# Moving split q and k through DRAM in slot order, and normalising rows on VectorE, in a three-layer transformer kernel

## The chip, the cores and the metric

One core of one Trainium2 chip runs the whole program. The metric is the device time of one execution in microseconds (us). Times of the kernel before: 1785.1 us in the median of three runs, from 1782.61 to 1785.16.

## The reference, cut to what matters

The input is x of shape 4 x 1024 x 128. Three layers follow each other: a transformer block f0 (causal attention and a mixture of four experts), an attention at, and the block f1 with the same weights as f0.

```python
x = x + 0.5 * ffn(layernorm(x))      # f0: causal attention, then experts
x = x + attn(layernorm(x))           # at: full attention with rotary embedding
x = x + 0.5 * ffn(layernorm(x))      # f1: as f0
# in each attention, 16 heads of 8 dimensions:
q, k = rms(h @ wq.T), rms(h @ wk.T)  # normalised per head
y = softmax(q @ k.T * 8 ** -0.5) @ v
```

The change touches the way of q and k from the projection to the score matmul, and the normalisation h.

## The kernel before, in words

**Stages.** The attention of all three layers runs in cycles, one for each layer and batch: 12 cycles, `k` = 0 to 3 for f0, 4 to 7 for at, 8 to 11 for f1. A cycle has four rounds `r` of four heads each (48 rounds). Cycles 0 to 3 run first (`attend(0)`), then the experts of f0, then cycles 4 to 11 (`attend(1)`), then the experts of f1. `end_stage` is a barrier of the four compute engines between these stages.

**A round.** TensorE makes scores (L524), ScalarE takes their exponential (L708), VectorE masks the diagonal blocks of causal layers (L1020, L1023), TensorE multiplies by V (L508), VectorE takes the sums out and divides (L987 to L997). TensorE has the scores of a unit issued ahead of the values of earlier units, in the order of a plan made in Python. A causal round has 12 steps, a full one 16; four steps of each are `turns`, and a turn carries one piece of work for the next cycle.

**The work for the next cycle.** `fills_of` lists it by (round, turn): transpose of the normalised rows ("X"), projections ("Q0", "Q1", "V"), transposes of q and k ("QT", "KT") for both halves `a` of the 1024 tokens. The last, ("KT", k, 1), has the turn (3, 1), in the second half of the last round. Ahead of them GpSimd normalises the rows (`normalise`, L1356), squares q and k (L1369) and scales them (L1378), and copies the layer-normed rows for the residual (`copy_rows`, L1401). VectorE drains the fills; for QT and KT it splits q and k into three bf16 parts, high, middle and low, in `QS` (L925 to L936). For k = 4 the same fills stand in `BESIDE`, beside the experts of f0.

**The operands of a score.** A head has 8 dimensions and 8 slots a dimension, 64 rows. Six slots hold the products of parts that the sum needs, one holds a shift of the exponent. `EQ` and `EK` hold these rows for four heads, in two buffers `par` = r % 2. SyncE fills them with SBUF-to-SBUF copies on its one queue: for each round 24 copies of 32 KB (L393) and four shifts of 4 KB from `SH` (L399).

```python
for r in range(NR):
    k, hg, par = r // HGS, r % HGS, r % 2
    if hg == 0:
        sp.wait_ge(s["qs_ready"], k + 1)      # all of QS of this cycle
    if r >= 2:
        sp.wait_ge(s["s_ready"], plan.last_unit[r - 2, ...] + 1)   # buffer free
    ...   # 24 copies, then (hg == 0) wait for sh_ready, then 4 shifts
```

TensorE waits for `copied` and `shifted` ahead of the first score of a round.

**The shifts.** `maxima` finds the row maxima that the shift needs, inside an `If` that runs its body only where a bound made from the gains is over a limit. On TensorE `maxima(k, units)` first waits for the exponential of the unit just issued (L460), then comes the `If` (L461); it is called right after the fill ("KT", k, 1). For k = 4 it is called at the start of `attend(1)`, after the barrier. VectorE marks `sh_ready` behind its own `If` (L981).

Of the kernel before, what the change touches and what calls it, by code (L numbers as in the profile page):

```python
# [21 lines left out]
P = 128  # L22
B, T, C = 4, 1024, 128
H, D = 16, 8
# [187 lines left out]
def build(nc, x_in, w_attn_in, w_ffn_in, rows_in, gains_in, rope_in, ident_in, out):  # L212
# [3 lines left out]
    with ctx:  # L216
# [37 lines left out]
        SHt = sb("SHt", [P, TB, HGS, HH, 2], BF16)  # L254
# [52 lines left out]
        s = {n: sem(n) for n in SEMS}  # L307
        copied = [sem(f"copied{k}") for k in range(2)]
        shifted = [sem(f"shifted{k}") for k in range(2)]
# [57 lines left out]
        @block.sync  # L367
        def _(sp):
            q0, q1 = FFN_COLS["qkv"]
            sp.dma_start(x_all[:, 0:TB, :], x_in[:, 0:TB, :]).then_inc(x_loaded[0], 16)  # L370
            sp.dma_start(rows[:, :], rows_in).then_inc(loaded, 16)
            sp.dma_start(w_ffn[:, q0:q1], w_ffn_in[:, q0:q1]).then_inc(loaded, 16)
            sp.dma_start(ident[:, :], ident_in).then_inc(loaded, 16)
            sp.dma_start(gains[:, :, :], gains_in).then_inc(loaded, 16)
            for k in range(1, B):
                sp.dma_start(x_all[:, TB * k:TB * (k + 1), :], x_in[:, TB * k:TB * (k + 1), :]).then_inc(x_loaded[k], 16)
            sp.dma_start(rope[:, :, :, :], rope_in).then_inc(weights_loaded, 16)
            sp.dma_start(w_ffn[:, q1:], w_ffn_in[:, q1:]).then_inc(weights_loaded, 16)
            sp.dma_start(w_attn[:, :], w_attn_in).then_inc(weights_loaded, 16)


            sp.wait_ge(cleared, 5)
            for r in range(NR):
                k, hg, par = r // HGS, r % HGS, r % 2
                if hg == 0:
                    sp.wait_ge(s["qs_ready"], k + 1)
                if r >= 2:
                    sp.wait_ge(s["s_ready"], plan.last_unit[r - 2, len(STEPS[causal_of(r - 2)]) - 1] + 1)
                for pair in range(2):
                    c = (HH * hg + 2 * pair) * D  # L390
                    for w, (E_, parts) in enumerate(((EQ, Q_PARTS), (EK, K_PARTS))):
                        for slot, part in enumerate(parts):
                            sp.dma_start(E_[slot:P:SLOTS, par, pair, :], QS[k % 2][c:c + 2 * D, w, part, :]).then_inc(copied[par], 16)  # L393
                if hg == 0:
                    sp.wait_ge(s["sh_ready"], k + 1)
                for pair in range(2):
                    for hh in range(2):
                        a = 2 * (HH * hg + 2 * pair + hh)
                        sp.dma_start(EQ[SLOT * hh + SHIFT:SLOT * hh + SHIFT + 2, par, pair, :],  # L399
                                     SH[k % 2][a:a + 2, :]).then_inc(shifted[par], 16)  # L400

            s1 = ffn_sems[CYCLES - 1]
            for g in range(NG):
                sp.wait_ge(s1["oe_used"], E * (g + 1))
                sp.dma_start(out[:, G * g:G * (g + 1), :], x_all[:, G * g:G * (g + 1), :]).then_inc(stored, 16)
            sp.wait_ge(stored, 16 * NG)

        @block.tensor
        def _(pe):
            over_limit = []  # L410

# [42 lines left out]
            def maxima(k, units):  # L454
# [58 lines left out]
            def scores(u):  # L513
                unit = plan.units[u]
                if unit.after_exp:
                    pe.wait_ge(s["exp_done"], unit.after_exp)
                for r, n, h, j, col, w in unit.pieces:
                    if n == 0 and h == 0:
                        pe.wait_ge(copied[r % 2], 16 * N_COPIES * (r // 2 + 1))
                        pe.wait_ge(shifted[r % 2], 16 * N_SHIFTS * (r // 2 + 1))  # L520
                    c, i, off, _ = STEPS[causal_of(r)][n]
                    pair, hh = h // 2, h % 2
                    rows_of = slice(SLOT * hh, SLOT * (hh + 1))
                    ins = nc.tensor.matmul(PS[:, unit.bank + j, col:col + w], EK[rows_of, r % 2, pair, i * P:(i + 1) * P],  # L524
                                           EQ[rows_of, r % 2, pair, c * GW + off:(c + 1) * GW], start=True, stop=True)
                ins.then_inc(s["s_ready"], 1)

            def attend(run):
                first, end = plan.run_units[run]
                for u in range(first, end):  # L530
# [3 lines left out]
                    for r, n, h, *_ in plan.units[u].pieces:  # L534
# [6 lines left out]
                        if what and what[0] == "KT" and what[2] == 1:  # L541
                            maxima(what[1], u + 1)

            def experts(k):
# [91 lines left out]
            maxima(0, 0)  # L636
# [4 lines left out]
            maxima(B, plan.run_units[0][1])  # L641
# [142 lines left out]
        def _(dve):  # L784
# [17 lines left out]
            marks = {"rows_ready": 0, "ri_ready": 0, "qs_ready": 0, "sh_ready": 0}  # L802
# [65 lines left out]

            def reduce_half(k, a):
# [31 lines left out]
            def drain(what):  # L901
# [15 lines left out]
                elif kind in ("QT", "KT"):  # L917
# [3 lines left out]
                    if k >= 2:  # L921
                        for par in range(2):
                            dve.wait_ge(copied[par], 16 * N_COPIES * HGS * (k - 1) // 2)
                    if w == 1 and ffn:
                        v.tensor_scalar(part[HI], bank, gain_k[:, :], None, ALU.mult).then_inc(s["split_step"], 1)  # L925
                        dve.wait_ge(s["split_step"], 3 * m + 1)
                        v.scalar_tensor_tensor(rest[:, :], bank, gain_k[:, :], part[HI], ALU.mult,
                                               ALU.subtract).then_inc(s["t_free"], 1)
                    else:
                        v.tensor_copy(part[HI], bank).then_inc(s["split_step"], 1)  # L930
                        dve.wait_ge(s["split_step"], 3 * m + 1)
# [3 lines left out]
                    dve.wait_ge(s["split_step"], 3 * m + 2)  # L935
                    v.tensor_tensor(part[LO], rest[:, :], part[MID], ALU.subtract).then_inc(s["split_step"], 1)  # L936
                    if w == 1 and a == 1:
                        dve.wait_ge(s["split_step"], 3 * m + 3)
                        mark("qs_ready")
# [9 lines left out]
            def maxima(k):  # L949
                m, done = maxima_of(k)  # L950
                causal = LAYERS[k // B][1]
                with dve.If(over_limit[0 if causal else 1]):
                    by_group = nq[:, :, :].rearrange("p t (w g c) -> p t w g c", w=2, g=HGS)
                    with dve.Fori(0, HGS) as hg:
                        for h in range(HH):
# [16 lines left out]
                            parts = SHt[:, :, bass.ds(hg, 1), h, :].rearrange("p t g k -> p (t g) k")  # L972
# [5 lines left out]
                    dve.wait_ge(m["sh_turned"], done // H + 1)  # L978
                    v.tensor_copy(SH[k % 2][:, :], PS[0:2 * H, 0:2, :].bitcast(BF16)[:, 0, :]).then_inc(m["sh_copied"], 1)
# [70 lines left out]
            def work(cycle, r, turn):  # L1050
# [4 lines left out]
                if what and what[0] == "W":  # L1055
                    for par in range(2):
                        dve.wait_ge(copied[par], 16 * N_COPIES * HGS * (cycle + 1) // 2)
# [61 lines left out]
            def experts(k):  # L1119
# [95 lines left out]
                def beside(g, place):  # L1215
                    if first_layer and (g, place) in BESIDE:
                        drain((BESIDE[g, place][:-1], B, int(BESIDE[g, place][-1])))

# [7 lines left out]
                for g in range(NG):  # L1226
# [30 lines left out]
                    if first_layer and g in (3, 5):  # L1257
                        rows_2(B + (3, 5).index(g))
                    add_expert(g, par, 2)
# [18 lines left out]
            rows_3(0)  # L1278
            drain(("X", 0, 0))
            drain(("Q0", 0, 0))  # L1280
# [51 lines left out]
            rows_2(1)  # L1332
            rows_3(1)
# [5 lines left out]
            maxima(B)  # L1339
# [5 lines left out]
        def _(pool):  # L1345
            rows_made = 0

            def normalise(k, a):

                if a == 0:  # L1350
                    pool.wait_ge(s["rows_ready"], k + 1)
                if a or k:
                    pool.wait_ge(s["t_ready"], fill_index["X", k - (a == 0), 1 - a] + 1)
                tiles = range(TB * (k % B) + G * a, TB * (k % B) + G * (a + 1))
                for j, t in enumerate(tiles):
                    ins = nc.gpsimd.tensor_scalar(hn[:, j, :], x_all[:, t, :], cl["mean"][:, t, :], cl["hr"][:, t, :],  # L1356
                                                  ALU.subtract, ALU.mult)
                ins.then_inc(s["hn_ready"], 1)
# [37 lines left out]
            def copy_rows(k):  # L1396

                if not LAYERS[k // B][1]:
                    return
                for t in range(TB * (k % B), TB * (k % B) + TB):  # L1400
                    nc.gpsimd.tensor_scalar(h0_all[:, t, :], x_all[:, t, :], cl["rstd"][:, t, :], cl["nmr"][:, t, :],  # L1401
                                            ALU.mult, ALU.add)

            def project(k):
                normalise(k, 0)
                normalise(k, 1)
                squares(k, 0)
                scale(k, 0)
                squares(k, 1)
                scale(k, 1)  # L1410
                copy_rows(k)
# [6 lines left out]
            normalise(0, 0)  # L1418
            normalise(0, 1)
            squares(0, 0)  # L1420
            scale(0, 0)
            squares(0, 1)
            scale(0, 1)
# [7 lines left out]
            copy_rows(0)  # L1431
# [58 lines left out]
```

## Time and profile before

| what | value |
|---|---|
| median of three runs | 1785.1 us |
| the profiled execution | 1784.74 us |
| its span, first to last instruction | 1783.0 us |
| mean granted TensorE clock | 0.939 of full speed |
| TensorE busy | 1509.7 us (85%) |
| ScalarE busy | 1276.1 us (72%) |
| VectorE busy | 820.5 us (46%) |
| GpSimd busy | 300.0 us (17%) |
| DMA traffic | 47.47 MB |

The span is 1.7 us shorter than the time of the same execution. The stages lie in the span as follows: start to 69 us, cycles 0 to 3 from there to about 435, experts of f0 to about 668, cycles 4 to 11 from 680 to about 1568, experts of f1 to the end. A busy share is a mean over these stages; what a change is worth is read in its stage, from the waits.

### The profile page before, as it was taken

How to read it: one execution, taken by the hardware profiler on the slowest of the kernel's cores; microseconds unless marked ns; L12 is line 12 of the kernel's file. 1: busy time of each engine (PE TensorE's matmuls, PEld its weight loads, DVE VectorE, ACT ScalarE, POOL GpSimd, SP SyncE). 2: the span in 40 equal slices, each digit the busy share in tenths (PEclk: the TensorE clock that was granted, in tenths of full speed). 3: DMA queues.
4: the chain of work that ended last, by engine and by line, in shares of the span. 5: the costliest groups of instructions: out<-in, count | busy, mean ns of one | idle time of the engine just before them, and what ended most of it. 6: DMA issues, size and time to landing. Idle time of an engine off the chain costs nothing.

```text
span 1783.0 us, 28029 instructions
## 1 busy us (share of the span) xinstructions
PE 1509.7 (85%) x10368; PEld 545.1 (31%) x10368; DVE 820.5 (46%) x2142; ACT 1276.1 (72%) x1420; POOL 300.0 (17%) x429
## 2 busy tenths in 40 slices
PE   3486869687999986989999989989787777889999
PEld 2121212112666551212212211212222221156666
DVE  5464645444465760241342341335746463444544
ACT  0386868696565446989989989988677777855654
POOL 6131212100001221221221211202122220000000
PEclk8698989898999998999999999999998898989999
DMA  2111111120000001101101101101111112100000
GB/s 101 38 38 36 40 30 40 27 45 9 1 1 1 1 10 28 33 18 30 31 20 31 26 20 32 24 20 44 30 39 28 42 27 45 27 1 13 13 12 12
DMA packets 40538, 47.47 MB, mean 27 GB/s; under 512 B 19504, under 2 KB 19760, under 8 KB 40240
## 3 DMA queue, kind: packets, MB, share of 16 engines
q1 hardware_dynamic: 40368, 45.21, 10.7%
q8 instruction: 105, 1.72, 0.4%
q14 instruction: 65, 0.53, 0.1%
HBM read 4.51 MB, written 2.10 MB: 4 GB/s over the span
## 4 chain that ended last, share of the span: by engine, by line
PE 56%; SPq 14%; DVE 10%; ACT 9%; issue 8%; DMA 2%; POOL 1%; ACTq 0%; DVEq 0%; POOLq 0%
PE PS L508 18%; PE PS L579 14%; SPq L393 13%; PE PS L524 11%; ACT probs L708 8%; PE PS L591 5%; PE PS L427 3%; DVE oT L987 2%; SPq L399 1%; DVE probs L1023 1%; PE PS L432 1%; DMA EQ<-SH 1%; DVE QS L936 1%; PE PS L563 1%; PE PS L422 1%
## 5 line engine op out<-in xcount | busy, mean ns | idle before, releaser
L708 ACT ACTIVATE probs<-PS 128x1024 f32<-128x1024 f32 (+3 forms) x982 | 1025.6, 1134 | 244.0 <-PE PS L524 238.8
L508 PE MATMUL PS<-probs,V 128*9 128x512 f32 (+3 forms) x5120 | 616.2, 553 | 76.1 <-DVE probs L1023 34.4
L524 PE MATMUL PS<-EQ,EK 64*128 64x512 bf16 (+3 forms) x2560 | 421.5, 365 | 148.7 <-DMA EQ<-SH 93.2
L524 PEld LDWEIGHTS PS<-EQ,EK 64*128 64x128 bf16 x2560 | 98.9, 95 | 659.1 <-ACT probs L708 397.6
L742 ACT ACTIVATE probs<-PS 128x512 f32<-128x512 f32 x208 | 122.0, 597 | 148.0 <-PE PS L579 147.4
L1020 DVE TENSOR_TENSOR probs<-probs,seen 128x512 f32<-128x512 f32 (+1 forms) x148 | 91.6, 630 | 231.2 <-ACT probs L708 231.2
L1356 POOL TENSOR_SCALAR hn<-x_all,mean,hr 128x128 f32<-128x128 f32 x96 | 79.3, 839 | 640.0 <-DVE marked L810 258.1
L987 DVE STREAM_TRANSPOSE oT<-PS 128x512 f32<-128x512 f32 x96 | 68.8, 717 | 243.2 <-PE PS L508 243.2
L508 PEld LDWEIGHTS PS<-probs,V 128*9 128x9 f32 x5120 | 79.0, 89 | 292.2 <-issue 208.8
L579 PE MATMUL PS<-probs,w_ffn 128*128 128x512 f32 x320 | 147.4, 600 | 0.0
L579 PE MATMUL PS<-QS,w_ffn 128*128 128x512 f32 x288 | 140.7, 617 | 0.0
L591 PE MATMUL PS<-w_ffn,probs 128*128 128x96 f32 x1024 | 119.9, 275 | 0.0
L591 PEld LDWEIGHTS PS<-w_ffn,probs 128*128 128x128 f32 x1024 | 117.6, 192 | 1.6 <-issue 1.4
L1378 POOL TENSOR_TENSOR nq<-nq,ri 128x256 f32<-128x256 f32 x96 | 62.1, 678 | 329.7 <-DVE marked L810 329.7
L653 ACT ACT_TABLE_LOAD x78 | 100.1, 1283 | 23.1 <-DVE lm L1144 21.2
L1023 DVE TENSOR_TENSOR probs<-probs,seen 128x512 f32<-128x512 f32 x128 | 87.9, 687 | 9.7 <-ACT probs L708 9.7
L1167 DVE SCALAR_TENSOR_TENSOR x_all<-PS,w,x_all 128x96 f32<-128x96 f32 x256 | 63.4, 310 | 63.0 <-PE PS L591 61.7
L1369 POOL TENSOR_TENSOR turn_a<-nq 128x256 f32<-128x256 f32 x96 | 60.9, 667 | 145.6 <-DVE nq L911 144.9
L579 PEld LDWEIGHTS PS<-probs,w_ffn 128*128 128x128 f32 x320 | 59.7, 192 | 68.3 <-issue 63.7
L911 DVE COPY nq<-PS 128x512 f32<-128x512 f32 x48 | 33.1, 691 | 87.5 <-PE PS L427 87.4
L579 PEld LDWEIGHTS PS<-QS,w_ffn 128*128 128x128 f32 x288 | 54.5, 198 | 58.6 <-issue 55.9
L908 DVE COPY hnT<-PS 128x512 f32<-128x512 f32 x24 | 16.6, 690 | 77.0 <-PE PS L422 77.0
(124 smaller groups left out, 974.3 us busy)
## 6 DMA issues: line engine op xcount, KB each, us to landing
EQ<-QS SPq DMA_DIRECT2D x576, 32.0 KB, 2.0
EK<-QS SPq DMA_DIRECT2D x576, 32.0 KB, 2.0
EQ<-SH SPq DMA_DIRECT2D x192, 4.0 KB
x_all<-x_in SPq DMA_DIRECT2D x4, 512.0 KB, 7.0
x_out<-x_all SPq DMA_DIRECT2D x8, 256.0 KB, 2.3
w_ffn<-w_ffn_in SPq DMA_DIRECT2D x1, 1794.0 KB, 10.5
w_attn<-w_attn_in SPq DMA_DIRECT2D x1, 256.0 KB, 10.4
w_ffn<-w_ffn_in SPq DMA_DIRECT2D x1, 192.0 KB, 3.2
```

Source lines behind the costliest of these rows:

```text
L393: sp.dma_start(E_[slot:P:SLOTS, par, pair, :], QS[k % 2][c:c + 2 * D, w, part, :]).then_inc(copied[par], 16)
L508: ins = nc.tensor.matmul(O_sums[BLOCK * h:BLOCK * h + D + 1, off:GW], V[:, k % 2, i, HH * (r % HGS) + h, :], probs[:, slot, col:col + GW - ...
L524: ins = nc.tensor.matmul(PS[:, unit.bank + j, col:col + w], EK[rows_of, r % 2, pair, i * P:(i + 1) * P], EQ[rows_of, r % 2, pair, c * GW + ...
L579: ins = nc.tensor.matmul(PS[:, u % H_RING, :], w_ffn[:, a:a + P], rhs, start=(k == 0), stop=(k == halves - 1))
L591: ins = nc.tensor.matmul(PS[:, 3 + e % OE_RING, j * OUTC:(j + 1) * OUTC], hid[source][:, k, j * P:(j + 1) * P], wffn(f"down{e}", k, MASKED ...
L653: act.preload_act_table_set(name)
L708: nc.scalar.activation(probs[:, unit.slot:unit.slot + unit.banks, 0:unit.width], PS[:, unit.bank:unit.bank + unit.banks, 0:unit.width], AC ...
L742: nc.scalar.activation(hid[name][:, half, :], PS[:, u % H_RING, :], ACT.Silu if name == "w1" else ACT.Gelu).then_inc(s["hid_act"], 1)
L987: v.transpose(oT[:, c, :], O_sums).then_inc(s["o_turned"], 1)
L1020: ins = v.tensor_tensor(block, block, seen[:, :].unsqueeze(1).broadcast_to([P, block.shape[1], P]), ALU.min)
L1023: ins = v.tensor_tensor(block, block, seen[:, :].unsqueeze(1).unsqueeze(1).broadcast_to([P, 2, 2, P]), ALU.min)
L1356: ins = nc.gpsimd.tensor_scalar(hn[:, j, :], x_all[:, t, :], cl["mean"][:, t, :], cl["hr"][:, t, :], ALU.subtract, ALU.mult)
```

## The change

Split q and k no longer go from `QS` to `EQ` and `EK` directly. Two DRAM tensors `q_rows` and `k_rows` (2 x 128 x 7 x 1024 bf16) hold for each dimension of each head its seven slots in order. For each cycle SyncE writes 12 times from `QS` (three runs of equal or consecutive parts for each half `a` and each of q and k, with a source of stride zero where a part is repeated) and twice from `SH`, waits for all of these, and then reads four times a round: 56 rows of two pairs of heads for each of two halves of `EQ` and of `EK`. The slots that hold constants are written once at the start. `qs_ready` is now counted for each half of q and k, so that the writes of a half start when it is there. The wait of TensorE ahead of the `If` moves into its body. For k = 4 both sides of `maxima` move from the start of `attend(1)` to the place (7, 1) beside the experts. `normalise` and `copy_rows` move from GpSimd to VectorE, at the turns (0, 0), (0, 2) and (0, 3), (1, 1), and beside the groups 3 and 4 of the experts.

```diff
-SLOTS = 8
-Q_PARTS = (LO, MID, HI, HI, HI, MID)
-K_PARTS = (HI, HI, HI, MID, LO, MID)
+Q_RUNS = ((0, 1, LO, 1), (1, 3, MID, 1), (3, 6, HI, 1))
+K_RUNS = ((0, 1, HI, 1), (1, 3, HI, 2), (3, 6, HI, 3))
-N_COPIES = 2 * 2 * len(Q_PARTS)
-N_SHIFTS = 4
+SLOTS = 7
+N_READS = 4
+WRITES = 4 * 3 + 2
...
-            for r in range(NR):
+            for k in range(2):
+                sp.dma_start(q_rows[k, :, SHIFT, :], EQ[:, 0, 0, :]).then_inc(constant, 16)
+                sp.dma_start(k_rows[k, :, SHIFT, :], EK[:, 0, 0, :]).then_inc(constant, 16)
+
+            def write(k, a, w):
+                sp.wait_ge(s["qs_ready"], 4 * k + 2 * a + w + 1)
+                if a == 0 and w == 0 and k >= 2:
+                    for par in range(2):
+                        sp.wait_ge(copied[par], 16 * N_READS * HGS * (k - 1) // 2)
+                of = (q_rows, k_rows)[w]
+                tokens = slice(a * GW, (a + 1) * GW)
+                for lo, hi, part, parts in (Q_RUNS, K_RUNS)[w]:
+                    source = QS[k % 2][:, w, part:part + parts, tokens]
+                    if parts < hi - lo:
+                        source = source.broadcast_to([P, hi - lo, GW])
+                    sp.dma_start(of[k % 2, :, lo:hi, tokens], source).then_inc(written, 16)
+
+            def read(r, w):
                 k, hg, par = r // HGS, r % HGS, r % 2
...
+                E_, of = ((EQ, q_rows), (EK, k_rows))[w]
+                heads = of[k % 2, :, :, :].rearrange("(g p h d) s t -> g h p (d s) t", g=HGS, p=2, h=2)
+                for hh in range(2):
+                    sp.dma_start(E_[SLOT * hh:SLOT * hh + D * SLOTS, par, :, :],
+                                 heads[hg, hh, :, :, :].rearrange("p r t -> r p t")).then_inc(copied[par], 16)
+
+            for k in range(CYCLES):
+                for a in range(2):
+                    for w in range(2):
+                        write(k, a, w)
+                sp.wait_ge(s["sh_ready"], k + 1)
+                if k == 0:
+                    sp.wait_ge(constant, 16 * 4)
+                shifts = q_rows[k % 2, :, SHIFT, :].rearrange("(h d) t -> h d t", d=D)
+                for part in range(2):
+                    sp.dma_start(shifts[:, part, :], SH[k % 2][H * part:H * (part + 1), :]).then_inc(written, 16)
+                sp.wait_ge(written, 16 * WRITES * (k + 1))
+                for r in range(HGS * k, HGS * (k + 1)):
+                    if r >= 2:
+                        sp.wait_ge(s["s_ready"], plan.last_unit[r - 2, len(STEPS[causal_of(r - 2)]) - 1] + 1)
+                    for w in range(2):
+                        read(r, w)
...
-                if units:
-                    pe.wait_ge(s["exp_done"], units)
                 with pe.If(over_limit[0 if causal else 1]):
+                    for signal, value in read:
+                        pe.wait_ge(signal, value)
...
+                    if k == B - 1 and (g, place) == max(BESIDE):
+                        maxima(B, (s["hid_act"], g * N_ACT + taken[12][1]), (s["hid_dve"], (g + 1) * N_DVE),
+                               (s["oe_used"], g * E), (t_free, fill_index["KT", B, 1] + 1))
...
-            maxima(B, plan.run_units[0][1])
             attend(1)
...
+            def normalise(k, a):
+                if a or k:
+                    dve.wait_ge(s["t_ready"], fill_index["X", k - (a == 0), 1 - a] + 1)
+                if a == 0:
+                    settle()
+                    dve.wait_ge(s["rows_ready"], k + 1)
+                for j, t in enumerate(range(TB * (k % B) + G * a, TB * (k % B) + G * (a + 1))):
+                    ins = v.tensor_scalar(hn[:, j, :], x_all[:, t, :], cl["mean"][:, t, :], cl["hr"][:, t, :],
+                                          ALU.subtract, ALU.mult)
+                ins.then_inc(s["hn_ready"], 1)
...
+                    if (r, turn) == (0, 0):
+                        normalise(k, 0)
+                    if (r, turn) == (0, 2):
+                        normalise(k, 1)
+                    if (r, turn) == (0, 3):
+                        copy_rows(k, 0)
+                    if (r, turn) == (1, 1):
+                        copy_rows(k, 1)
```

## Rows read from the trace of the kernel before

**Rows 1.** The page: the chain that ended last, by engine.
```profile
PE 56%; SPq 14%; DVE 10%; ACT 9%; issue 8%; DMA 2%; POOL 1%; ACTq 0%; DVEq 0%; POOLq 0%
```
**Rows 2.** Waits of PE, whole span: total us, times, longest us.
```profile
PE PS L524 <- issue: 37.4, 9, 5.1
PE PS L508 <- DVE probs L1023: 34.4, 26, 1.7
```
**Rows 3.** Waits of PE, 55 to 440 us (cycles 0 to 3).
```profile
PE PS L524 <- DMA EQ<-SH: 52.0, 7, 27.8
```
**Rows 4.** Waits of PE, 1250 to 1575 us (cycles 8 to 11).
```profile
PE PS L524 <- DMA EQ<-SH: 27.1, 5, 8.4
```
**Rows 5.** Timeline of SP's queue: start, duration, instructions.
```profile
143.43 4.79 SPq L393 DMA_DIRECT2D EQ<-QS  x6
...
160.21 2.45 SPq L399 DMA_DIRECT2D EQ<-SH  x4
...
1372.67 4.56 SPq L393 DMA_DIRECT2D EQ<-QS  x6
```
**Rows 6.** Timeline of PE, cycle 0 into cycle 1; in brackets the idle time before.
```profile
68.83 1.47 PE L524 MATMUL PS<-EQ,EK 64*128 64x512 bf16 x8 [27.83 <-DMA EQ<-SH]
...
139.86 0.66 PE L441 MATMUL PS<-ident,nq 128*128 128x128 f32 x4
144.42 0.40 PE L524 MATMUL PS<-EQ,EK 64*128 64x128 bf16 x4 [3.91 <-issue]
...
156.74 0.83 PE L508 MATMUL PS<-probs,V 128*9 128x384 f32 x8
163.89 1.04 PE L524 MATMUL PS<-EQ,EK 64*128 64x512 bf16 x4 [6.32 <-DMA EQ<-SH]
```
**Rows 7.** Timeline of PE, cycle 9 into cycle 10.
```profile
1383.78 0.83 PE L508 MATMUL PS<-probs,V 128*9 128x384 f32 x8
1393.00 1.04 PE L524 MATMUL PS<-EQ,EK 64*128 64x512 bf16 x4 [8.39 <-DMA EQ<-SH]
```
**Rows 8.** Busy times in a stretch, then granted clock, DMA share, GB/s.
```profile
164.00:170.00 6.00, 5.61 (x32) 0.77 (x29) 1.39 (x3) 4.13 (x5) 0.00 (x0) 0.59 0.23 52
```
**Rows 9.** Timeline of ACT at the fill KT of cycle 1.
```profile
139.97 1.02 ACT L708 ACTIVATE probs<-PS 128x1024 f32<-128x1024 f32 x1 [1.55 <-PE PS L524]
```
**Rows 10.** Timeline of POOL at the start.
```profile
12.36 3.13 POOL L1356 TENSOR_SCALAR hn<-x_all,mean,hr 128x128 f32<-128x128 f32 x4 [2.01 <-DVE nmr L865]
```
**Rows 11.** Timeline of DVE at the start.
```profile
46.90 0.69 DVE L936 TENSOR_TENSOR QS<-rest,QS 128x512 bf16<-128x512 f32 x1
...
51.78 0.06 DVE L810 MEMSET marked<- 128x1 f32 x1
```
**Rows 12.** Timeline of all engines, from the experts of f0 into cycle 4.
```profile
658.83 0.69 DVE L936 TENSOR_TENSOR QS<-rest,QS 128x512 bf16<-128x512 f32 x1
...
660.23 5.49 PE L591 MATMUL PS<-w_ffn,probs 128*128 128x96 f32 x48
...
668.36 0.06 DVE L810 MEMSET marked<- 128x1 f32 x1 [0.70 <-DVEq L332]
...
679.88 1.46 PE L524 MATMUL PS<-EQ,EK 64*128 64x512 bf16 x6 [14.16 <-DMA EQ<-SH]
```
**Rows 13.** Timeline of SP's queue at the start: issues of the weight loads.
```profile
0.80 0.39 SPq L370 DMA_DIRECT2D x_all<-x_in  x1
...
5.04 1.85 SPq L378 DMA_DIRECT2D w_ffn<-w_ffn_in  x1
6.94 0.65 SPq L379 DMA_DIRECT2D w_attn<-w_attn_in  x1
```
**Rows 14.** The page's DMA issues: count, KB each, median us to landing.
```profile
w_attn<-w_attn_in SPq DMA_DIRECT2D x1, 256.0 KB, 10.4
```
**Rows 15.** The line L405, the stores of 256 KB to DRAM.
```profile
DMA to landing us min/median/max: 2.0/2.3/4.4
```
**Rows 16.** Groups by line: busy us, mean ns.
```profile
L875 DVE TENSOR_SCALAR var<-red 128x128 f32<-128x128 f32 x24 | 5.4, 227 | 0.8
```

More of the change, by code:

```diff
@@ L307, in build @@
         s = {n: sem(n) for n in SEMS}
+        constant = sem("constant")
+        written = sem("written")
         copied = [sem(f"copied{k}") for k in range(2)]
-        shifted = [sem(f"shifted{k}") for k in range(2)]
         ffn_sems = {B - 1: {n: sem(f"f0_{n}") for n in FFN_SEMS}, CYCLES - 1: {n: sem(f"f1_{n}") for n in FFN_SEMS}}
@@ L410, in _ @@
             over_limit = []
+            t_free = s["t_free"]
             def fill(what):
@@ L541, in attend @@
                         if what and what[0] == "KT" and what[2] == 1:
-                            maxima(what[1], u + 1)
+                            maxima(what[1], (s["exp_done"], u + 1))
             def experts(k):
@@ L867, in rows_3, with copy_rows @@
                 marks["rows_ready"] += 1
+            def normalise(k, a):
[8 more added lines that the diff above has]
+                ins.then_inc(s["hn_ready"], 1)
+            def copy_rows(k, a):
+                if not LAYERS[k // B][1]:
+                    return
+                for t in range(TB * (k % B) + G * a, TB * (k % B) + G * (a + 1)):
+                    step(v.tensor_scalar(h0_all[:, t, :], x_all[:, t, :], cl["rstd"][:, t, :], cl["nmr"][:, t, :],
+                                         ALU.mult, ALU.add))
             def reduce_half(k, a):
@@ L934, in drain @@
                     v.tensor_copy(part[MID], rest[:, :]).then_inc(s["split_step"], 1)
[L935 to L939, printed above, removed]
+                    dve.wait_ge(s["split_step"], 2 * m + 2)
+                    v.tensor_tensor(part[LO], rest[:, :], part[MID], ALU.subtract).then_inc(s["qs_ready"], 1)
                 elif kind == "Y":
@@ L1055, in work @@
                 if what and what[0] == "W":
-                    for par in range(2):
-                        dve.wait_ge(copied[par], 16 * N_COPIES * HGS * (cycle + 1) // 2)
+                    dve.wait_ge(written, 16 * WRITES * (cycle + 1))
                     turn_outputs(cycle - B + 1, 0, 0, ffn_sems[cycle]["yT_ready"])
@@ L1217, in beside @@
                         drain((BESIDE[g, place][:-1], B, int(BESIDE[g, place][-1])))
+                    if first_layer and (g, place) == max(BESIDE):
+                        maxima(B)
                 def turned(g):
@@ L1258, in experts @@
                         rows_2(B + (3, 5).index(g))
+                    if first_layer and g in (3, 4):
+                        normalise(B, g - 3)
                     add_expert(g, par, 2)
@@ L1332, in _ @@
             rows_2(1)
+            for a in range(2):
+                copy_rows(0, a)
             rows_3(1)
@@ L1346, in _ @@
             rows_made = 0
[L1348 to L1358, printed above, removed]
             def squares(k, a):
@@ L1394, in scale @@
                 ins.then_inc(s["nq_ready"], 1)
[L1396 to L1402, printed above, removed]
-            def project(k):
[L1405 to L1411, printed above, removed]
+            def project(k):
+                for a in range(2):
+                    squares(k, a)
+                    scale(k, a)
             nc.gpsimd.memset(EK[:, :, :, :], 1.0).then_inc(cleared, 1)
```

54 lines of the change are left out of this document (17 added, 37 removed).

## The prediction

> **What bounds the kernel now.** I read the page first, for the chain of waits: 14% of the span is the issuing of SyncE's queue [rows 1], which moves data and computes nothing. Then TensorE's waits: in cycles 0 to 3 it waits 52.0 us in 7 waits for the last shift copy into EQ [rows 3], in cycles 8 to 11 27.1 us in 5 [rows 4], and once 14.16 us after the experts of f0 [rows 12]. These make all of that wait in the span. Then the queue's timeline around one handover of cycles, 143 to 164 us. When the last half of k is split, SyncE starts 28 issues at 143.43 and ends at 162.66, 0.69 us each; the data is there at 163.9 and TensorE has stood still since 157.57 [rows 5, 6]. So the handover is bound by the count of issues. Within a cycle the copies of a round run beside the round before it: 28 issues of 0.69 are 19.2 us, and the causal rounds with projections are just longer than that. In cycles 5 to 8 no such wait shows: their handovers come out of full rounds, 16 steps instead of 12.
>
> A second stall shows in TensorE's timeline, 3.91 us of "issue" right behind the last KT transposes (139.86 + 0.66 to 144.42) [rows 6], nine such waits, 37.4 us in all [rows 2]. It has two parts: until the exponential of the unit just issued ends (139.97 + 1.02 = 140.99, so 0.47 us) [rows 9], and 3.43 us for the `If` whose body is jumped over.
>
> I call t0 the end of the last split of k: 143.4 for cycle 1.
>
> **The change, part by part.**
>
> *Handover.* Behind t0 there are now 3 writes, 2 shift writes, a wait for all writes, and 4 reads. An issue costs between 0.39 us (x_all) and 1.85 us (the largest load) [rows 13]; the copies of before take 0.8 [rows 5] and w_attn 0.65 [rows 13]. I take 0.65, as one issue is one instruction whatever it moves. The writes are 768 KB for each half of q or k (128 rows x 6 slots x 1 KB), the reads 896 KB a round (4 x 112 rows x 2 KB). Rate: the loads at the start, 4400 KB by their shapes, begin at 0.80 us [rows 13] and the last lands 10.4 us behind its issue at 6.94 + 0.65, at 18.0 [rows 13, 14]: 4.51 MB in 17.2 us, 262 GB/s. Stores of 256 KB to DRAM land in 2.0 to 4.4 us, 2.3 in the median [rows 15]; taking the least as the fixed part, the slowest leaves 2.4 us for 256 KB, 109 GB/s, and the median 0.3 us, far above 262. I take 262, the row with the most bytes, and keep 109 as the slow end. Chain: the two shift writes are issued by t0 + 3.3 and land 2.0 later, at t0 + 5.3; the 768 KB of k, 3.0 us at 262 GB/s, are in by then too (the half of q before it is some 5 us older). Then a first read issue of 0.65, about 1.3 us until data flows (the fixed 2.0 less its own issue), and 3.5 us for 896 KB: t0 + 10.7.
>
> TensorE runs dry at t0 + 14.2 in cycle 0 (157.57) [rows 6] and at t0 + 12.0 in the tightest case, cycle 9 (1383.78 + 0.83 against 1372.6) [rows 5, 7]. So by the sum these waits go: in f0 three of about 6.3 us at handovers and the rest of the 24.2 us (52.0 less the first 27.83) in cycle 3, where rounds without projections are shorter than 28 issues; in f1 all 27.1. Together 24.2 + 27.1 = 51.3 us. What is late next is ScalarE, 4.13 us busy in 6 even behind a stall [rows 8]; it is not full.
>
> *Clock.* For 6 us behind such a stall TensorE runs at 0.59 of full clock, 1.2 instead of 2.4 GHz for most of it, with 5.61 us busy [rows 8]: 5.61 x 0.41 = 2.3 us lost. Six handovers: 13.8 us. If the stall stays, this stays.
>
> *Start.* GpSimd's four normalisations take 3.13 us at 12.36, and all wait for them [rows 10]; on VectorE four of a 128x128 tensor_scalar with constants take 4 x 0.227 = 0.9 [rows 16]. So t0 moves from 47.6 [rows 11] to 45.4. Here `sh_ready` binds: 51.78 [rows 11] less 2.2 is 49.6, plus 1.3 for two issues, 2.0 to land, 0.65 + 1.3 + 3.5 for the read: 58.4. The first score was at 68.83 [rows 6]: 10.4 us gained.
>
> *From the experts of f0 into cycle 4.* The `If` of k = 4 now stands among the experts, where TensorE is the bound: 3.4 us, and 2.3 us of slow clock behind it if that is as behind a handover. TensorE's last product ended at 660.23 + 5.49 = 665.7, and the barrier was passed by 668.3 [rows 12]; both come 5.7 us later, the barrier at 674.0. The reads are there at t0 + 10.7 = 659.5 + 10.7 = 670.2 [rows 12], so the barrier binds: 679.88 less 674.0 is 5.9 gained.
>
> *The wait into the body.* 0.5 us at ten calls: 5 us. The jump stays.
>
> *Normalising on VectorE.* 96 + 64 instructions of 0.227 us, 36 us in all, on an engine that is 46% busy. Nothing costs it if they lie beside ScalarE's and TensorE's work; all of it, 36 us, if each delays a mask that TensorE waits for. TensorE waits 34.4 us for masks already, 26 times, 1.7 us at most [rows 2]. The new work comes in groups of four, 0.9 us, half of the longest of these waits, and most of its turns carry only a drain. So I take 5 us, near the low end; what GpSimd no longer does was off the path but for the start.
>
> *DRAM constants.* Four writes of 256 KB once, as soon as GpSimd has cleared EQ and EK; the first read waits for them, but they are issued long before q and k exist, so 1.05 MB, 4.0 us at 262 GB/s, lie beside the first projections: nothing. Without that cover, 4 us.
>
> Sum: 51.3 + 13.8 + 10.4 + 5.9 + 5.0 - 5.0 = 81.4 us gained. From the profiled execution's 1784.7 us, which is 0.4 below the median of the three runs, this gives 1703.3.
>
> **A rule beside a row.** The `If` costs TensorE 3.43 us between the exponential's end and the next score, while SyncE's queue issues nothing until 143.43 [rows 5, 6, 9]; taken as it is, it stays and costs the sum nothing. The Trainium skill, "Runtime: NRT & Kernel Launch", section "Instruction fetch mechanics", says that a taken branch to outside the pages held makes a DMA fetch before the engine can go on. The trace agrees so far as the stall is there. That rule speaks against the change: the fetch would now meet the writes of q's last half, and if that doubled it the time were that of rival 2, 1737 instead of 1703.
>
> **Rivals.**
> 1. *The way through DRAM is slow* (the other side). Every read waits for writes to DRAM. With the chain x us longer the start loses x, cycle 4 x - 3.8 (674.0 - 670.2), four handovers x - 3.0 each (14.2 - 0.5 - 10.7, TensorE coming 0.5 earlier), two x - 0.8, and the 13.8 us of slow clock come back: 8x - 3.6. The 81.4 us are gone at x = 10.6, when 768 + 896 KB, 1.70 MB, take 17.1 us instead of 6.5: 100 GB/s. At 109 GB/s, the slowest store [rows 15], x = 9.1 and the time 1703 + 69 = 1772; at 80 GB/s, x = 14.8 and 1703 + 115 = 1818. For it: the store of 4.4 us. Against it: the median store and the loads.
> 2. *The jump gets dearer.* The writes of q's last half are under way as TensorE jumps. Were each stall doubled by it, ten times 3.4 us: 1737. For it: the place in time. Against it: nothing in this trace shows the two together.
> 3. *VectorE becomes the bound in causal cycles.* All 36 us instead of 5, 31 more: 1734. For it: the mask waits that exist. Against it: its busy share, and GpSimd's idleness at the turn (0, 0).
> 4. *Half the slack is gone.* Issues of 1.85 us for the larger transfers, or a rate of some 150 GB/s (11.4 us instead of 6.5): x = 5, 8 x 5 - 3.6 = 36: 1740. For it: 1.85 us is in the trace. Against it: that load moves 1.8 MB, and the issues of 32 KB and of 512 KB are alike, 0.80 and 0.39 [rows 5, 13].
>
> **How the numbers follow.** Forecast 0.58, 1703.3 us, own range 1688 to 1718: 15 up if VectorE costs 20 instead of 5; 15 down if it costs nothing and the eight rounds of cycles 3 and 11, paced by SyncE now, gain 1.2 us each beyond their waits. Rival 4 0.13, rival 2 0.12, rival 3 0.10, rival 1 0.07, of which 0.04 beyond the point where it decides. The range takes in rivals 2 to 4 and a little below the own range, 1686 to 1742; rival 1 and the far ends, under 2 in 10, are left out. A difference under 0.2%, 3.6 us, can't be told from none. Faster 0.94, same 0.02, slower 0.04.
>
> **What the profile would show.** Right: no row "waits for DMA" over 1 us at the starts of cycles 1 to 3 and 9 to 11; a first score near 58 us; SyncE's part of the chain under 3%; the 3.4 us "issue" waits still there, one of them now among the experts; granted clock near 1.00 in the first 6 us of a cycle; rows of about 0.23 us for the normalisation on VectorE. Wrong: landing times of the writes or reads above 6 us; issues well over 0.65 us; TensorE's wait for the masks above 50 us; "issue" waits of 5 us and more.

## The result, and the profile after

The changed kernel takes 1685.6 us (median of 4 runs, 1683.29 to 1687.08) beside 1784.1 us before (4 runs, 1782.61 to 1785.16): a ratio of 0.9447, 95% interval 0.9431 to 0.9464. It gains 98.5 us where 81.4 were forecast, and the median lies 0.4 us under the low end of the range. The profiled execution spans 1683.3 us, 99.7 less than before, so the traces can be set against each other stage by stage.

From the page of the kernel after: the busy times, the chain that ended last (answering [rows 1]) and three of the DMA issues (count, KB each, median us to landing, where the profile has one).
```profile
PE 1490.2 (89%) x10368; PEld 543.7 (32%) x10368; DVE 864.7 (51%) x2290; ACT 1274.0 (76%) x1420; POOL 180.2 (11%) x269
...
PE 60%; DVE 14%; ACT 13%; issue 9%; DMA 2%; POOL 1%; SPq 1%; DVEq 0%; ACTq 0%; POOLq 0%
...
EQ<-q_rows SPq DMA_DIRECT2D x96, 224.0 KB
...
q_rows<-QS SPq DMA_DIRECT2D x24, 384.0 KB, 2.9
...
q_rows<-QS SPq DMA_DIRECT2D x24, 128.0 KB, 1.8
```
SyncE's queue fell from 14% of the chain to 1%. TensorE's waits over the whole span answer to [rows 2] (total us, times, longest us):
```profile
PE PS L534 <- DVE probs L1068: 34.4, 26, 1.7
PE PS L549 <- DMA EK<-k_rows: 29.0, 4, 21.9
...
PE PS L549 <- issue: 20.8, 8, 2.8
```
Of the 29.0 us of DMA waits, 21.9 are the first score of all, which no earlier round can cover, and 5.4 the first score behind the experts. What is left is 1.7 us at the starts of cycles 10 (0.5) and 11 (1.2). The 52.0 us of [rows 3] are down to that first wait and the 27.1 of [rows 4] to the 1.7. The waits for masks are what they were, to the tenth. The "issue" waits fell from 37.4 to 20.8, of which the prediction had allowed for 5.0.

TensorE's timeline of the kernel after, answering to [rows 6]: the first score, the last KT transposes of cycle 1, the score behind the jump, and cycle 1's first score.
```profile
61.54 1.46 PE L549 MATMUL PS<-EQ,EK 64*128 64x512 bf16 x8 [21.93 <-DMA EK<-k_rows]
...
132.63 0.66 PE L467 MATMUL PS<-ident,nq 128*128 128x128 f32 x4
136.12 0.39 PE L549 MATMUL PS<-EQ,EK 64*128 64x128 bf16 x4 [2.84 <-issue]
...
149.32 0.39 PE L549 MATMUL PS<-EQ,EK 64*128 64x512 bf16 x2
```
The last row has no bracket: cycle 1 begins without a wait, 13.3 us behind the last split of k (136.05), where TensorE had stood still for 6.32 us. The six microseconds from there on answer to [rows 8] (busy time of PE, PEld, DVE, ACT, POOL, then the granted clock):
```profile
149.00:155.00 6.00, 5.09 (x48) 1.00 (x40) 2.98 (x8) 6.00 (x9) 0.00 (x0) 1.00 0.62 153
```
The clock is 1.00 instead of 0.59, and ScalarE is full. SyncE's queue of the kernel after, at the same handover ([rows 5]): three writes of k, two of the shift, four reads.
```profile
136.08 2.63 SPq L400 DMA_DIRECT2D k_rows<-QS  x3
138.76 1.08 SPq L419 DMA_DIRECT2D q_rows<-SH  x2
141.50 0.77 SPq L407 DMA_DIRECT2D EQ<-q_rows  x2
142.32 2.06 SPq L407 DMA_DIRECT2D EK<-k_rows  x2
```

By stages, from the starts of the same instruction in both traces, with the sum's terms sorted into them (the wait's 5.0 us as 0.5 a call; VectorE's 5 us belong to no single stage):

| stage | before, us | after, us | gained | forecast |
|---|---|---|---|---|
| up to the first score | 68.83 | 61.54 | 7.3 | 10.4 |
| cycles 0 to 3 | 367.45 | 336.69 | 30.8 | 32.6 |
| experts of f0, up to cycle 4's first score | 243.60 | 231.85 | 11.8 | 5.9 |
| cycles 4 to 7 | 522.76 | 507.99 | 14.8 | 2.0 |
| cycles 8 to 11 | 366.82 | 331.72 | 35.1 | 35.5 |
| experts of f1, end | 213.54 | 213.51 | 0.0 | 0.0 |
| VectorE's normalising | | | | -5.0 |

Cycles 4 to 7 have no handover wait in either trace, and they gained most beyond the forecast. In the kernel before, the jump of one of them looks like this on TensorE and then on ScalarE:
```profile
785.77 0.66 PE L441 MATMUL PS<-ident,nq 128*128 128x128 f32 x4
790.35 1.03 PE L524 MATMUL PS<-EQ,EK 64*128 64x512 bf16 x3 [3.93 <-issue]
```
```profile
791.42 1.45 ACT L708 ACTIVATE probs<-PS 128x1536 f32<-128x1536 f32 x1 [4.47 <-PE PS L524]
```
In the kernel after, the same place on TensorE and then on ScalarE:
```profile
736.64 0.66 PE L467 MATMUL PS<-ident,nq 128*128 128x128 f32 x4
738.73 0.60 PE L549 MATMUL PS<-EQ,EK 64*128 64x512 bf16 x3 [1.43 <-ACT probs L735]
```
```profile
732.25 5.57 ACT L735 ACTIVATE probs<-PS 128x1536 f32<-128x1536 f32 x4
739.36 2.96 ACT L735 ACTIVATE probs<-PS 128x1536 f32<-128x1536 f32 x2 [1.54 <-PE PS L549]
```
Before, TensorE first waited at the `If` until ScalarE had finished all it had (786.95), and then jumped, with ScalarE empty. After, the jump begins while ScalarE still works off four units, until 737.82. The row puts TensorE's 1.43 us down to ScalarE because it finished within them, but the last 0.9 are still the jump; ScalarE stands 1.54 us instead of 4.47.

What a jump waits for is in the trace. Loads of instructions stand in the profile as a kind of their own (packets, MB, share of the DMA engines); those of q8 are 16 KB each, and TensorE's, as experiment 4 will show. During the stall behind cycle 1's KT transposes one of them moves, first in the kernel before (141 to 144.4 us) and then in the changed one (133.3 to 136.2, where the writes are under way on q1):
```profile
q8 instruction: 1, 0.02, 1.7%
```
```profile
q1 hardware_dynamic: 400, 0.39, 39.3%
q8 instruction: 1, 0.02, 2.0%
```
It starts at 142.02 and at 133.70, and TensorE is back 2.40 and 2.43 us later. All nine stalls of each kernel have such a load, and TensorE is back 2.4 to 2.9 us behind its start. Before, the load starts 0.9 to 1.5 us behind the end of ScalarE's work; after, from 1.1 us ahead to 0.4 us behind the end of the transposes. That is what the wait's place changes.

The clock shows the stalls too. Six microseconds behind the first and last such jumps of the kernel before (cycles 5 and 8; the times are in the rows):
```profile
790.00:796.00 6.00, 5.62 (x30) 0.73 (x31) 0.26 (x3) 3.44 (x3) 3.13 (x4) 0.72 0.20 43
...
1180.00:1186.00 6.00, 6.00 (x26) 0.66 (x25) 1.12 (x7) 2.90 (x2) 0.00 (x0) 0.50 0.20 44
```
and of the kernel after:
```profile
739.00:745.00 6.00, 5.97 (x47) 0.91 (x44) 1.39 (x7) 5.52 (x4) 0.00 (x0) 1.00 0.45 146
...
1117.00:1123.00 6.00, 5.83 (x36) 0.88 (x36) 3.13 (x11) 4.14 (x3) 0.00 (x0) 1.00 0.46 149
```

### The profile page after: what moved, and what is told of

It reads as the page before. It is cut to its first block, busy times and chain, and to the rows that moved or that the text cites. A ratio compares the mean times of both kernels' runs of the same rounds, so it can differ in the third digit from the quotient of the medians.

```text
span 1683.3 us, 27027 instructions
## 1 busy us (share of the span) xinstructions
PE 1490.2 (89%) x10368; PEld 543.7 (32%) x10368; DVE 864.7 (51%) x2290; ACT 1274.0 (76%) x1420; POOL 180.2 (11%) x269
## 4 chain that ended last, share of the span: by engine, by line
PE 60%; DVE 14%; ACT 13%; issue 9%; DMA 2%; POOL 1%; SPq 1%; DVEq 0%; ACTq 0%; POOLq 0%
PE PS L534 19%; PE PS L604 15%; ACT probs L735 12%; PE PS L549 12%; PE PS L616 6%; PE PS L453 3%; DVE oT L1032 2%; DVE probs L1068 2%; PE PS L458 1%; DVE QS L982 1%; DVE probs L1065 1%; DMA EK<-k_rows 1%; DVE red L920 1%; PE PS L588 1%; DVE QS L980 1%
## 5 line engine op out<-in xcount | busy, mean ns | idle before, releaser
L534 PE MATMUL PS<-probs,V 128*9 128x512 f32 (+3 forms) x5120 | 602.7, 540 | 72.9 <-DVE probs L1068 34.4
L549 PE MATMUL PS<-EQ,EK 64*128 64x512 bf16 (+3 forms) x2560 | 417.1, 358 | 74.4 <-DMA EK<-k_rows 29.0
L1416 POOL TENSOR_TENSOR turn_a<-nq 128x256 f32<-128x256 f32 x96 | 58.4, 638 | 814.8 <-DVE nq L958 814.1
L467 PE MATMUL PS<-ident,nq 128*128 128x128 f32 x192 | 33.0, 300 | 14.9 <-POOL nq L1425 10.0
```

Of the source, the lines that this page charges most:

```text
L534: ins = nc.tensor.matmul(O_sums[BLOCK * h:BLOCK * h + D + 1, off:GW], V[:, k % 2, i, HH * (r % HGS) + h, :], probs[:, slot, col:col + GW - ...
```

## Experiments

Ratios are against the kernel before on the same chip, with 95% intervals; 98.5 us is the gain to be divided. Where two variants are set against each other their medians are subtracted.

**1. Kernel before, the wait alone moved into the body.**
```
-                if units:
-                    pe.wait_ge(s["exp_done"], units)
                 with pe.If(over_limit[0 if causal else 1]):
+                    if units:
+                        pe.wait_ge(s["exp_done"], units)
```


> The kernel before with one edit: TensorE's wait for the last exponential moves into the body of the If, which is not run. Theory 1 (the jump itself is hidden behind work already issued, once no wait stands ahead of it): cycles 4 to 7 gain 3 to 4 us each, as ScalarE no longer runs dry; in causal cycles the gain is swallowed, since the 28 issues behind the last split of k bind the handover as before. Together 12 to 16 us faster, about 1770 us, and the issue waits in cycles 4 to 7 under 2 us. Theory 2 (the prediction's: only the time until the exponential ends goes, 0.5 us at each call, and the jump stays): 2 to 5 us faster, 1780 us, issue waits of 3.4 us in cycles 4 to 7.

1775.29 us, 0.9951 (0.9938 to 0.9965): 8.6 us gained. TensorE's waits in this kernel:
```profile
PE PS L524 <- DMA EQ<-SH: 109.0, 16, 27.7
...
PE PS L524 <- issue: 12.9, 6, 2.5
```
At the ten jumps of the attention stages TensorE now stands 16.6 us instead of 38.2 ("issue", and three remainders of 0.97 to 1.41 us that the rows put down to ScalarE, as above; one such of 0.81 before), and the handover waits rose by 15.8 (93.2 in 13 waits, to 109.0 in 16): 5.8 are left, and the span of the profiled execution is 6.8 us shorter. So the wait's place is worth 2.2 us a call and not 0.5, but with 28 issues a round most of it is waited away at the next handover, in attention cycles too, which had no such wait before. Neither theory's time came out: the first had not seen that.

**2. Changed kernel, the wait put back ahead of the `If`** (at the ten calls that have the choice).
```
-                with pe.If(over_limit[0 if causal else 1]):
-                    for signal, value in read:
-                        pe.wait_ge(signal, value)
+                for signal, value in read:      # for k != B
+                    pe.wait_ge(signal, value)
+                with pe.If(over_limit[0 if causal else 1]):
```


> The changed kernel with the wait for the exponential put back ahead of the If at the ten calls in the attention stages (the call among the experts stays as changed). Theory 1: cycles 4 to 7 lose 12 to 15 us and the causal cycles about 1 us and a little clock each: 1702 to 1708 us. Theory 2: 5 us, 1690.

1707.94 us, 0.9586 (0.9553 to 0.9620): 22.3 us lost. TensorE's waits in this kernel:
```profile
PE PS L553 <- issue: 37.8, 9, 4.9
```
The "issue" waits are back at their old total, 17.0 above the changed kernel's. Two of them, on TensorE's timeline, in a causal cycle and in an attention cycle:
```profile
136.44 0.40 PE L553 MATMUL PS<-EQ,EK 64*128 64x128 bf16 x4 [4.09 <-issue]
...
744.99 1.03 PE L553 MATMUL PS<-EQ,EK 64*128 64x512 bf16 x3 [4.23 <-issue]
```
and six microseconds behind the second (columns as above):
```profile
745.00:751.00 6.00, 6.00 (x26) 0.66 (x28) 0.00 (x0) 2.90 (x2) 0.00 (x0) 0.50 0.46 134
```
The low clock is back as well. From cycle 4's first score to the start of f1's experts this execution needs 18.8 us more than the changed kernel (862.1 against 843.3).

**3. Changed kernel, GpSimd normalises again** (`normalise` and `copy_rows` back in its `project`, their calls taken out of VectorE's turns).
```
-                    if (r, turn) == (0, 0):
-                        normalise(k, 0)
...
+                normalise(k, 0)      # gpsimd, project(k)
+                normalise(k, 1)
```


> The changed kernel with the normalisation and the copies of rows back on GpSimd, all else as changed. If VectorE pays nothing for them (TensorE's waits for masks were 34.4 us before and after): 2 to 5 us slower, from the start and the experts of f0, 1688 to 1691 us. By the prediction's term of 5 us for VectorE, less the 2.2 us of the start: 3 us faster, 1683.

1690.67 us, 0.9480 (0.9447 to 0.9513): 5.1 us slower. The intervals overlap a little, the runs (1688.06 to 1690.89 against 1683.29 to 1687.08) don't. The mask waits, 34.4 us with the work on VectorE, are 34.7 us without it. So VectorE pays nothing that shows, and the move is a small gain: of the 5.5 us between the spans 3.2 lie in the experts of f0, where the last split comes 1.8 us earlier with the move.

**4. Changed kernel, a body of a quarter of the length.**
```
-                    with pe.Fori(0, HGS) as hg:
-                        for h in range(HH):
-                            n = done + HH * hg + h
+                    with pe.Fori(0, H) as head:
+                        for n in [done + head]:
```


> The changed kernel with the body of TensorE's If written as one loop over 16 heads instead of a loop over 4 groups with 4 heads written out: about a quarter of the instructions to jump over, the same computation. If the stall is the fetch of a far jump target: the 2.8 us issue waits in causal cycles shrink to under 1 us, and with the slow clock behind them 2 to 4 us go in each of 6 to 7 causal cycles: 1660 to 1673 us. If the stall is the branch itself, whatever its distance: no change, 1684 to 1687.

1672.29 us, 0.9379 (0.9348 to 0.9410): 13.3 us gained. No "issue" wait for scores is left. The page of this kernel counts fewer loads of instructions, where that of the changed kernel has 105; only TensorE's instructions differ:
```profile
q8 instruction: 89, 1.46, 0.4%
```
Something else comes instead of the stalls (TensorE's waits in this kernel):
```profile
PE PS L548 <- DMA EK<-k_rows: 40.3, 7, 20.7
```
Without the jump TensorE reaches the handover earlier and now waits there for the reads, 1.98 to 3.90 us in five handovers, one of them on its timeline:
```profile
146.97 0.72 PE L548 MATMUL PS<-EQ,EK 64*128 64x512 bf16 x4 [2.15 <-DMA EK<-k_rows]
```
So the time came out as expected, but not its place: cycles 0 to 3 last 0.4 us longer than in the changed kernel, and cycles 4 to 7 are 8.7 us shorter. (The profiled execution took 1678.39 us, 6.1 above the median, so its rows show only a part of the gain.)

**5. Changed kernel, cycle 4's maxima back behind the barrier**, on both engines.
```
-                    if k == B - 1 and (g, place) == max(BESIDE):
-                        maxima(B, ...)
...
             end_stage(pe, 2)
+            maxima(B)
```


> The changed kernel with both calls of maxima for k = 4 back at the start of the second attention stage, behind the barrier. Theory 1 (a jump costs TensorE nothing where work lies issued ahead of it, as among the experts): sh_ready comes 8 us later, at the barrier, and the shift writes, their wait and the reads (11 us in the changed kernel from mark to first score) all stand behind it: about 7 us slower, 1691 to 1694 us. Theory 2 (the prediction's: the jump costs 5.7 us among the experts): those 5.7 come back, and it is about 1 us slower, 1686 to 1688.

1691.96 us, 0.9486 (0.9469 to 0.9503): 6.4 us lost. Cycle 4's first score in this kernel, and then in the changed one:
```profile
636.33 1.46 PE L549 MATMUL PS<-EQ,EK 64*128 64x512 bf16 x6 [12.28 <-DMA EK<-k_rows]
```
```profile
615.28 0.60 PE L467 MATMUL PS<-ident,nq 128*128 128x128 f32 x4
615.71 1.92 PE L616 MATMUL PS<-w_ffn,probs 128*128 128x96 f32 x16
...
630.08 1.46 PE L549 MATMUL PS<-EQ,EK 64*128 64x512 bf16 x6 [5.36 <-DMA EK<-k_rows]
```
Among the experts the jump behind the transposes at 615.28 shows no idle time at all, where the prediction charged 3.4 us and a slow clock: its load of instructions starts at 613.15, 2.7 us ahead of their end. What the early place gives is `sh_ready`: SyncE's shift writes go out at 620.20 in the changed kernel and, behind VectorE's barrier, at 626.78 here:
```profile
626.78 1.50 SPq L419 DMA_DIRECT2D q_rows<-SH  x2
```
The first score is 6.25 us later, as they are 6.58.

**6. Changed kernel, twice the issues for the same bytes:** each write of 128 partitions as two of 64, each read one pair of heads at a time.
```
-                    sp.dma_start(of[k % 2, :, lo:hi, tokens], source).then_inc(written, 16)
+                    for c in range(0, C, C // 2):
+                        sp.dma_start(of[k % 2, c:c + C // 2, lo:hi, tokens], source[c:c + C // 2, :, :]) ...
```


> The changed kernel with every write split in two halves of the partitions and every read in its two pairs of heads: 24 writes a cycle and 8 reads a round for the same bytes in the same pieces. At 0.37 to 0.45 us an issue the chain behind the last split of k grows by 7 issues, about 3 us. If the count of issues still sets the handover: the start and cycle 4 lose 3 us each, the two tight handovers 3 to 4 with some slow clock, the others little: 8 to 20 us slower, 1694 to 1706. If bytes set it: no change, 1684 to 1688.

1706.24 us, 0.9567 (0.9550 to 0.9585): 20.6 us lost, with 42.3 us of DMA waits instead of 29.0. On SyncE's queue the last half of k takes 4.80 us to issue, where three writes took 2.63:
```profile
138.42 4.80 SPq L401 DMA_DIRECT2D k_rows<-QS  x6
```
At the starts of cycles 10 and 11 the last split is 14.0 and 14.2 us ahead of the first score instead of 11.4 and 11.7. So the count of issues still tells in the handover; that each transfer is also half as large was not tried apart. (The profiled execution took 1701.13 us, 5.1 below the median.)

**7. The way through DRAM alone:** edits 2, 3 and 5 together.


> The way through DRAM alone: the changed kernel with normalisation on GpSimd, the wait ahead of the If, and maxima for k = 4 behind the barrier, all as before. If the parts add, 22 us for the wait and 5 for the normalisation as measured, and 7 for maxima by theory 1: about 1720 us. If the wait costs more when handovers are short (alone in the kernel before it was worth 8.6 us): between 1705 and 1715.

1719.0 us, 0.9632 (0.9612 to 0.9651): 65.1 us below the kernel before on its chip. With 22.3 for the wait, 5.1 for the normalising and 6.4 for the maxima that makes 98.9, against 98.5 measured: the parts add up.

**8. Edit 4, and VectorE's constants of the start made earlier** (the block from `dve.wait_ge(lower_made, 2)` on stands ahead of `reduce_half(0, 1)`).


> The changed kernel with the short body of the If and with VectorE's constants (the gains, their bound, the scaled expert weights, loading the limit) made in the idle time ahead of the first split of q instead of behind the last split of k. sh_ready then comes about 0.6 instead of 4 us behind the last split at the start, and the first score 3 us earlier: 1667 to 1671 us against 1672.3 with the short body alone. If something else sets the first score (the writes of the last half of k): no change, 1671 to 1674.

1670.15 us, 0.9366 (0.9348 to 0.9385), the first score at 57.99, 1.9 us earlier than in edit 4 and not 3. The gain over edit 4, 2.1 us, is within the intervals.

**9. Edit 8, and the first round of a cycle reads its tokens in halves:** tokens 0 to 511 are read as soon as the first half of q and k is split, their shifts straight from SH, so that behind the last split only the second half is left; it is waited for at step 4.
```
+                sp.wait_ge(written[0], 16 * WRITES[0] * (k + 1))
+                for w in range(2):
+                    read(first, w, 0, GW, early)
+                for w in range(2):
+                    write(k, 1, w)
...
+                for w in range(2):
+                    read(first, w, GW, T, copied[first % 2])
```


> On top of the short body and the early constants: the first round of each cycle reads the first 512 tokens of q and k as soon as their writes are in, half a round before the last split of k, and gets the shifts of these tokens straight from SBUF; the other 512 tokens are read behind the last split and are needed only from the fifth step of the round. If the handover waits that came back with the short body (3.2 us each in f0, 5.2 in f1, with slow clock behind them) are the chain behind the last split: they go, and 15 to 25 us with them, start included: 1645 to 1656 us. If they are transfer rate, shared with the writes: they stay in part, 1660 to 1668.

1653.06 us (1651.97 to 1654.1), 0.9264 (0.9248 to 0.9281): 17.1 us below edit 8, and the fastest kernel here. Of the DMA waits one is left, the first of all (TensorE's waits in this kernel):
```profile
PE PS L570 <- DMA EQ<-SH: 16.3, 1, 16.3
```

**10. Kernel before, edits 1 and 4 together.**


> The kernel before, its 28 copies a round as they were, with the wait in the body of the If and the short body. If the 28 issues behind the last split bind every causal handover, what the jump gives back is waited away at the next handover: within 4 us of the 1775.3 us that the wait in the body alone gave. If the jump is on the path by itself: 13 us less than that, as in the changed kernel, about 1762.

1766.58 us, 0.9902 (0.9884 to 0.9920): 8.7 us below edit 1. TensorE's waits in this kernel:
```profile
PE PS L523 <- DMA EQ<-SH: 117.3, 18, 26.5
```
No stall of a jump is left, and the handover waits are 8.3 us longer than in edit 1. The outcome is between what the theories said. Of the 9.9 us between the two spans 6.0 lie in ten handovers (cycles 1 to 7 and 9 to 11): from the last split to the first score they take 19.45 us in the mean instead of 20.05. The issues are as many, and go faster.

## Why the prediction fell short

**The handovers: right.** The 51.3 us of waits in cycles 0 to 3 and 8 to 11 went, but for 1.7. The chain from the last split to the first score was put at 10.7 us; at the starts of cycles 10 and 11, where TensorE did wait, it measures 11.3 (1298.4 to 1309.74) and 11.7 (1383.7 to 1395.36). Reads and writes are issued in 0.40 and 0.44 to 0.45 us in the median, below the 0.65 taken. The writes were in at t0 + 5.2 and 5.3, as put; from the first read's issue to the score it took 6.2 and 6.4 us, where 5.45 were put. So the chain was 0.6 to 1.0 us longer; rival 4 needed 5, rival 1 10.6. (The sum counted the last load's issue twice, as the time to landing starts with it: the rate by its rows is 273 GB/s and not 262, which makes the chain put 0.1 us shorter.)

**The clock at the handovers: it recovered,** 1.00 instead of 0.59 [rows 8]. Its 13.8 us weren't measured by themselves. ScalarE is full in that window after the change, so part of them may not reach the end: cycles 0 to 3 gained 1.8 us less than forecast although the wait's place, next, was worth 4.4 there (344.6 us from the first score to the first expert in experiment 2, 340.2 in the changed kernel) and not 1.5.

**"The wait into the body. 0.5 us at ten calls: 5 us. The jump stays." This step failed.** It is worth 22.3 us (experiment 2). The prediction cut the stall of [rows 6] into 0.47 us of waiting and 3.43 of jump and took away the first piece alone. But the two pieces do not stay as they are when one goes. The wait ahead of the `If` held the jump, and the load of its target, until TensorE and ScalarE had run out of work. With the wait behind it, the load starts while matmuls and exponentials already issued still run. In the causal cycles, whose units are short, 2.5 to 2.8 us of about 4 remain.

In cycles 4 to 7 ScalarE is the bound: it is busy for 474 us in both kernels, of 522.8 and 508.0. Its waits there for scores, before and after (total us, times, longest us):
```profile
ACT probs L708 <- PE PS L524: 61.8, 40, 18.7
...
ACT probs L735 <- PE PS L549: 38.2, 38, 9.9
```
The longest is the start of the stage; without it 43.1 and 28.3 are left, and the difference, 14.8 us, is all that the stage gained. At the four jumps ScalarE stood 15.4 us before (4.47, 1.16, 4.94, 4.80) and 5.7 after (1.54, 0.28, 1.96, 1.91): 9.7 us. The other 5 lie in the ten microseconds behind these jumps (9.0 before, 4.0 after). There the clock was 0.50 to 0.76 before, and after one of four windows shows 0.72; the prediction counted the clock only at handovers. What the clock alone took is not shown: at the second of the jumps no load stands, but a little later TensorE stood another 1.71 us (918.72 to 920.43), behind a load that starts at 917.98.

**The `If` among the experts: the same mistake, other place.** 5.7 us charged, nothing found; putting it back behind the barrier costs 6.4 (experiment 5). Without them the reads bind and not the barrier: by the prediction's own terms that is 9.7 us (679.88 less 670.2) and not 5.9. The last split came 3.0 us earlier in the stage than before, of which experiment 3 takes back 1.8, and the chain took 11.6 us (618.5 to 630.08) and not 10.7: together the 11.8 that the stage gained.

**VectorE: 5 us charged, none paid.** The rows that show it (busy us and mean ns behind the bar):
```profile
L904 DVE TENSOR_SCALAR hn<-x_all,mean,hr 128x128 f32<-128x128 f32 x96 | 26.4, 338 | 0.6 <-DVEq L334 0.3
```
One takes 338 ns, not 227, and still no mask came later. Rival 3 falls with experiment 3.

**The start: 3.1 us short.** The first score came at 61.54, not 58.4: `sh_ready` at 50.62 instead of 49.6, two issues of shift writes took 2.26 us instead of 1.3, and from their end to the score it was 8.6 us, where 7.45 were put.

**Rival 2, the jump dearer beside the writes: no.** In the six causal cycles of the changed kernel 225 to 283 KB of writes move while the instructions are loaded, and in the kernel before none. The load takes 0.88 to 1.01 us with them and 0.88 to 1.39 without, and TensorE is back 2.40 to 2.50 us behind its start with them and 2.39 to 2.93 without. The Trainium skill, "Runtime: NRT & Kernel Launch", section "Instruction fetch mechanics", says that a taken branch out of the window that is held stops the engine until the target is fetched. The trace agrees: a load of 16 KB of instructions stands in each of the nine stalls, and experiment 4, with 89 loads instead of 105, has none of these stalls.

**What stays open.** It is open why the same issues take 0.6 us less a handover with the short body in the kernel before (experiment 10), which is most of what edit 4 gains there.

**The sum.** Against the forecast the stages of the table stand at -3.1, -1.8, +5.9, +12.8 and -0.4, and VectorE's 5.0 were not paid: 18.4 us more than the 81.4 in the span of the profiled execution, 17.1 in the medians. The two stages that carry it, +5.9 and +12.8, are those in which a jump was mispriced; in the first, 3.0 us are the earlier split.

## What to carry to other kernels

A wait that stands ahead of a branch is not priced by its own length: it holds the branch back until the work that could have hidden it has run out. Put waits behind jumps, or make the jumped body short, and price a stall by what the other engines have left to do when it begins. And where one stall is removed, look for the next chain at the same place: here the shorter body uncovered the reads, and reading half of the tokens early took 17 us more.

## What the hardware showed unexpectedly

The length of a loop body that is never entered costs time: 37.8 us of "issue" waits, 20.8 or none, by the wait's place and the body's length, with the same work done. The stall is a load of 16 KB of instructions, and TensorE was back 2.4 to 2.9 us behind the start of that load, with writes beside it or without. TensorE's granted clock fell to 0.50 to 0.76 in the six microseconds behind jumps of 4 to 5 us, and to 0.50 behind the 2.84 us that the changed kernel leaves in cycle 1 (136.1 to 142.1), not behind handovers alone. And a round trip from SBUF to DRAM and back, nine issues and 1.7 MB, took 11.3 to 11.7 us from the last split to the first score.
